# Eight cores, four attention and expert layers: second attention's key turns, value products and output turns take other places, and two value products of the fourth attention move behind its head

### Which function is being tuned?

```python
# second attention: 32 heads of 8, over 128 context rows per batch
q, k, v = x @ Wq.T, ctx @ Wk.T, ctx @ Wv.T      # split into heads
q, k = rmsnorm(q), rmsnorm(k)
out = softmax(q @ k.T * 8 ** -0.5) @ v
# third attention: one head, keys and values are the context itself
out = softmax(mask(x @ ctx.T / 16)) @ ctx
# fourth attention: 2 heads of 128, no softmax
Q, K, V = x @ Wh, ctx @ Wh, ctx @ Wh
A = maximum(abs((Q @ K.T / sqrt(128) * decay).sum(over batches)), 1)
out = relu(x @ wg) * groupnorm(A @ V) @ wo
# after each: x = x + out, then x = x + experts(layernorm(x))
```

### Which lines change?

The key turns of the last four batches leave the first expert layer and stand at the start of the second attention, each with a bank of its own; their copies stand after the query's root on ScalarE. The first scores wait for all key copies. The value product of the last batch stands behind the first two score units, the copy of its bank behind the first exponential, and value banks are 4 and 7 instead of 4 and 5. Both output turns of the first half stand between the last two mixings, and the last mixed copy is on VectorE instead of ScalarE. The last two value products of the fourth attention leave the third attention, where two idle products take their place, and stand before and after the fourth's token turn. The counts of idle products change for the turns 2 and 6.

```diff
-TURNS_AFTER = [[], [0], [1], [2], [3]]
+TURNS_AFTER = [[], [0], [1]]
+LATE_TURNS, LATE_TURN_BANKS = [2, 3], {2: 0, 3: 1}
...
-WARM_TURN = [0, 0, 5, 0, 1, 1, 3, 1]
-WARM_TURNED = [1, 1, 1, 1, 1, 0, 1, 1]
-WARM_QUERIES, WARM_GROUP_NORM = 1, 2
+WARM_TURN = [0, 0, 2, 0, 1, 1, 0, 1]
+WARM_TURNED = [1, 1, 1, 1, 1, 0, 0, 1]
+WARM_QUERIES, WARM_WEIGHTS, WARM_GROUP_NORM = 1, 2, 2
...
+        def turned_keys_bank(w):
+            return LATE_TURN_BANKS.get(w, X_BANK)
+
...
-        V3_BANKS = [1, 3, 1, 3]
+        V3_BANKS, VALUE_BANKS = [1, 3, 1, 4], [4, 7]
...
@@ key_turns (TensorE)
-                else:
+                elif w not in LATE_TURNS:
                     pe.wait_ge(kt_ready, w)
                 for k in range(K):
                     for t in range(2):
-                        last = pe.transpose(ps[:, X_BANK, (2 * k + t) * P:(2 * k + t + 1) * P],
+                        last = pe.transpose(ps[:, turned_keys_bank(w), (2 * k + t) * P:(2 * k + t + 1) * P],
                                             kf[:, 2 * w + t, k * P:(k + 1) * P], ident[:, :])
@@ experts (TensorE)
-                    pe.wait_ge(v3_ready, 4)
+                    pe.wait_ge(v3_ready, 3)
@@ attend1 (TensorE)
-                pe.wait_ge(kt_ready, B // 2)
+                for w in LATE_TURNS:
+                    key_turns(w)
                 turn(2)
...
                 last.then_inc(qnt_ps, 1)
-                values(B - 1)
...
-                    if u >= 2:
+                    if u < 2:
+                        pe.wait_ge(kt_ready, B // 2)
+                    else:
                         pe.wait_ge(sk_ready, 2 * (u - 1))
...
-                    if u == 0:
-                        pe.wait_ge(vo_ready, B // 2 + 2)
+                    pe.wait_ge(vo_ready, B // 2 + max(1, w - 1))
...
                     if u < len(UNITS):
                         scores(u)
-                    if u > LAST_UNIT:
-                        output_turn(0, u - LAST_UNIT - 1)
+                    if u == 1:
+                        values(B - 1)
                     if u >= 2:
                         mix(u - 2)
+                    if u == LAST_UNIT + 1:
+                        for r in range(2):
+                            output_turn(0, r)
@@ attend2 and retain (TensorE)
                 pe.transpose(ps[:, 5, 0:P], ex[:, :], ident[:, :]).then_inc(ept_ps, 1)
-                for b in (6, 7):
-                    values3(b)
+                stay_busy(WARM_WEIGHTS)
...
                 last.then_inc(g3_ps, 1)
+                values3(6)
                 turn(6)
+                values3(7)
                 pe.wait_ge(g3_ready, 1)
@@ ScalarE
             act.activation(q_y[:, :], qss[:, :], ACT.Abs_reciprocal_sqrt, bias=rms_eps[:, :], scale=1.0 / HD1).then_inc(qrs_ready, 1)
+            for w in LATE_TURNS:
+                key_copy(w)
             values(0)
             table(ACT.Exp)
-            values(1)
             for u in range(len(UNITS)):
...
+                if u == 0:
+                    values(1)
...
             mixed_copy(1, 0)
-            mixed_copy(1, 1)
...
             values3(2)
-            values3(3)
             experts(2)
...
             copy(g3[:, :, :].rearrange("p h d -> p (h d)"), ps[:, 5, 0:D]).then_inc(g3_ready, 1)
+            values3(3)
@@ attended (VectorE), after the first half's products with the reciprocals
+                    if c == 0:
+                        mixed_copy(1, 1)
```

More of the change, by code:

```diff
@@ L755, in values @@
                 def values(b):
-                    last = project(ps[:, 4 + (b - B // 2) // 2, b % 2 * D:(b % 2 + 1) * D], lambda k: kv_w[:, k, D:2 * D],
+                    last = project(ps[:, VALUE_BANKS[(b - B // 2) // 2], b % 2 * D:(b % 2 + 1) * D], lambda k: kv_w[:, k, D:2 * D],
                                    lambda k: ct[:, k, keys(b)])
@@ L763, in attend1 @@
                     values(b)
-                stay_busy(WARM_QUERIES)
+                stay_busy(WARM_QUERIES, bank=UP_BANK + 1)
                 pe.wait_ge(qn_ready, 1)
@@ L917, in key_copy @@
                 copy(kt[:, :, 2 * w * P:2 * (w + 1) * P],
-                     ps[:, X_BANK, :].rearrange("p (k t) -> p k t", k=K)).then_inc(kt_ready, 1)
+                     ps[:, turned_keys_bank(w), :].rearrange("p (k t) -> p k t", k=K)).then_inc(kt_ready, 1)
             def mixed_copy(c, r):
@@ L1056, in values @@
                 copy(vo[:, b:b + 2, :, 0:G4].rearrange("p b g e -> p (b g) e"),
-                     ps[:, 4 + i, :].rearrange("p (g e) -> p g e", e=G4)).then_inc(vo_ready, 1)
+                     ps[:, VALUE_BANKS[i], :].rearrange("p (g e) -> p g e", e=G4)).then_inc(vo_ready, 1)
             first_groups(1)
```

### What did one profiled run look like?

The page is one execution under the profiler, slowest core; times in us unless marked ns, Lnnn a source line. Parts: engine busy times, 40 slices in busy tenths (PEclk is TensorE's granted clock), DMA queues, the critical chain, the costliest instruction groups (busy, mean ns, idle before and its releaser), DMA issues.

```text
span 164.1 us, 2942 instructions; the slowest of 8 cores (163.0 to 164.2 us)
## 1 busy us (share of the span) xinstructions
PE 156.1 (95%) x1066; PEld 124.9 (76%) x1066; DVE 107.5 (66%) x288; ACT 90.9 (55%) x169; POOL 25.9 (16%) x31
## 2 busy tenths in 40 slices
PE   7899989999998989999999999999999999999993
PEld 6674447678887879989966887888889976778992
DVE  4538964645678946858955789898648947465501
ACT  5225353488976857579686194858469432202420
POOL 2601204120139971000010100000000010110000
PEclk9999999999999999999999999999999999999999
DMA  5899999973795500039992029999999561000000
GB/s 75 221 353 330 318 321 340 312 276 121 215 313 170 206 0 4 0 104 296 278 303 81 0 58 324 270 306 351 313 337 384 161 196 59 6 0 0 0 0 32
DMA packets 9573, 30.48 MB, mean 186 GB/s; under 512 B 1484, under 2 KB 3543, under 8 KB 8024
## 3 DMA queue, kind: packets, MB, share of 16 engines
q1 hardware_dynamic: 9414, 30.30, 58.1%
q10 hardware_dynamic: 146, 0.01, 0.1%
HBM read 30.17 MB, written 0.13 MB: 185 GB/s over the span
## 4 chain that ended last, share of the span: by engine, by line
PE 75%; DVE 12%; DMA 5%; issue 2%; ACT 2%; SPq 1%; POOL 0%; DVEq 0%; ACTq 0%
PE ps L680 21%; PE ps L696 18%; PE ps L542 6%; DMA ct<-ctx_t 5%; PE ps L688 5%; PE ps L554 3%; PE ps L799 3%; PE ps L781 3%; PE ps L519 2%; PE ps L595 2%; PE ps L744 2%; PE ps L526 1%; PE ps L809 1%; DVE minus_means L1196 1%; DVE work L1188 1%
## 5 line engine op out<-in xcount | busy, mean ns | idle before, releaser
L904 ACT ACTIVATE high_ring<-up_ring 128x1024 fp32r<-128x1024 f32 (+5 forms) x36 | 30.1, 886 | 7.1 <-DMA up_ring<-w_in 7.1
L696 PE MATMUL ps<-down_ring,ht 128*128 128x256 f32 (+1 forms) x138 | 32.9, 380 | 0.0
L1283 DVE TENSOR_TENSOR low_ring<-up_ring,high_ring 128x1024 fp32r<-128x1024 f32 (+4 forms) x30 | 28.7, 995 | 0.0
L680 PE MATMUL ps<-high_ring,xt_h 128*128 128x512 f32 (+5 forms) x72 | 27.3, 384 | 0.0
L696 PEld LDWEIGHTS ps<-down_ring,ht 128*128 128x128 f32 (+1 forms) x138 | 24.7, 190 | 3.1 <-issue 0.3
L680 PE MATMUL ps<-low_ring,xt_h 128*128 128x512 f32 (+5 forms) x72 | 25.2, 356 | 0.0
L680 PE MATMUL ps<-high_ring,xt_l 128*128 128x512 f32 (+5 forms) x72 | 19.8, 356 | 0.0
L481 POOL TENSOR_TENSOR rstd<-var_eps,mhalf 128x1 f32<-128x1 f32 x8 | 4.7, 590 | 93.9 <-DVE var_eps L1146 82.7
L990 ACT ACTIVATE s_act<-ps,rstd 128x512 f32<-128x512 f32 (+5 forms) x18 | 10.8, 601 | 13.4 <-PE ps L680 13.2
L680 PEld LDWEIGHTS ps<-high_ring,xt_h 128*128 128x128 f32 x72 | 13.6, 189 | 1.7
L680 PEld LDWEIGHTS ps<-low_ring,xt_h 128*128 128x128 f32 x72 | 13.6, 189 | 1.7
(11 more groups left out here) (219 smaller groups left out, 232.6 us busy)
## 6 DMA issues: line engine op xcount, KB each, us to landing
up_ring<-w_in SPq DMA_DIRECT2D x11, 1024.0 KB, 9.7
down_ring<-w_in SPq DMA_DIRECT2D x12, 512.0 KB, 9.4
down_ring<-w_in SPq DMA_DIRECT2D x4, 384.0 KB, 7.4
up_ring<-w_in SPq DMA_DIRECT2D x2, 768.0 KB, 13.0
ct<-ctx_t SPq DMA_DIRECT2D x2, 512.0 KB, 8.2
cn<-ctx_n SPq DMA_DIRECT2D x1, 1024.0 KB, 12.9
up_ring<-w_in SPq DMA_DIRECT2D x2, 512.0 KB, 12.8
rest_w<-rest_in SPq DMA_DIRECT2D x1, 1024.0 KB, 14.8
```

The source lines that it names most:

```text
L680: last = pe.matmul(dst, src[:, k, :], half(g, a, a + group.width), start=p == 0, stop=p == len(parts) - 1)
L696: last = pe.matmul(ps[:, Y_BANK, 0:D], ht[0:size, g % 2, a:a + P], down_ring[0:size, slot, c * D:(c + 1) * D], start=first and c == 0, sto ...
L904: return act.activation(dst, src, ACT.Copy)
L1283: last = dve.tensor_tensor(low_halves(g, a, b), weights(g, a, b), highs(g, a, b).bitcast(F32), ALU.subtract)
```

### How fast was the old version?

| what | value |
|---|---|
| time, median of 3 runs | 167.07 us (166.79 to 167.18) |
| the profiled execution's own time | 166.22 us |
| its span, slowest core (core 4) | 164.2 us |
| spans of the eight cores | 163.0 to 164.2 us |
| mean granted TensorE clock of the cores | 0.979 to 1.000 |
| TensorE busy (PE) | 156.1 us, 95% |
| VectorE busy (DVE) | 107.5 us, 66% |
| ScalarE busy (ACT) | 90.9 us, 55% |
| chain that ended last | PE 75%, DVE 12%, DMA 5% |

### What was expected?

The prediction took TensorE as nearly always the releaser, so it summed what leaves its chain of waits: 0.67 + 0.25 + 0.4 - 0.2 = 1.1 us gained, giving 165.9 us, range 165.1 to 166.9.

### Faster or slower?

Faster: a run takes 1.3% less time than it did.

| what | before | after |
|---|---|---|
| time, median of 6 runs | 167.12 us (166.40 to 167.59) | 164.56 us (164.37 to 166.21) |
| ratio, 95% interval | | 0.9874 (0.9837 to 0.9911) |
| span, slowest core | 164.2 us (core 4) | 162.7 us (core 5) |
| TensorE busy | 156.1 us, 95% | 154.5 us, 95% |
| idle products, records on TensorE | 54 | 44 |

Some later executions, of the kernels in the experiments and of the kernel before beside them, ran slower on two or more cores, at a granted clock near 0.83 on the slowest, and took 186 to 188 us; no number here uses them.

A forecast was written before the change was run, and what follows sets the result against it.

The forecast's parts named there:

- the largest term: Head of the second attention: two key turns leave TensorE's chain between the last down products; gain 0.67 us.
- the last mixings: End of the second attention: only TensorE's order changes, and the copy moved to VectorE was already due; 0 us.
- the key turns moved to the head of the second attention: Two turns of 0.44 us go behind the down products; the token turn loses 0.21 of 0.88; gain 0.67 us.
- the fourth attention: Two value products replace idle products; the second is 0.22 us longer and delays the next products; loss 0.2 us.
- the value product behind the scores: Second attention: last value product moves behind two score units; scores start earlier, 0.15 us taken back; gain 0.25 us.
- The first step: Second attention: without the last value product ahead of them, the first scores could start about 0.4 us earlier.
- The second: Second attention: behind two score units the last value product fills a wait for VectorE; no separate size given.
- Third attention: Without two value products (0.89 us) beside the weights' copy, context could start near 88.85 instead of 89.25; gain 0.4 us.
- The rival that would have made the kernel slower: Second attention: late key and value copies on ScalarE delay scores and exponentials about 1.2 us; near 167.6 us; slower 0.10.

### Why the prediction fell short

The direction was right, and so was the largest term's mechanism: the key turns left TensorE's chain of waits. Four terms of the sum were off: the last mixings, put at nothing, gave 0.34 us; the key turns moved to the head of the second attention gave 0.87 instead of 0.67; the fourth attention lost 0 instead of 0.2; and the value product behind the scores, counted as a gain of 0.25, cost 0.17. Three were too low and one too high: the gain of 0.25 that did not come stood in for gains that had been left out, which was luck. From the turn of the hidden units in the first expert layer's third group (the hidden turn below) to the last sum on VectorE, the change gains 1.59 us (124.28 to 122.69 us, median of the cores).

The times fell by more, 2.6 us by the medians and 2.1 by the ratio (1.5 to 2.7). With 1.59 us alone the time would have been near 165.5 us, inside the range; what put it below 165.1 was not attributed and stays open. It need not belong to the change. The part ahead of the hidden turn is not touched by it, and the cores reach that turn between 36.0 and 37.3 us before the change and between 35.9 and 37.2 us after it in the two profiled executions, which differ by 1.69 us (166.22 and 164.53). The changed kernel with only the last value product put back ahead of the scores takes as long from that turn to the last sum (122.63 us), yet its times were 165.50 to 166.03 us.

**Main cause: key turns out of the first expert layer, 0.87 us.** Two key turns of 0.44 us each stood on TensorE between the last down products. Behind those products they stand where TensorE had nothing to do but idle products while VectorE normed the tokens. With this part alone put back, the way from the hidden turn to the query transposes took 10.80 us again instead of 9.93 (10.81 before), and the last sum came 0.88 us later. The prediction took 0.21 us off, because eight transposes and two idle products last 1.32 us where five idle products had lasted 1.11. That step failed: the idle products did not set when the token turn began. VectorE did. Its norm starts when the last down product is done, and the turn's weight load follows 1.09 us later in both kernels; before the change that load waited 0.20 us for VectorE behind the last idle product, on all eight cores. A chain that is followed back through TensorE shows the idle products there, though the norm ran beside them and ended last.

**The last value product behind two score units: a loss of 0.17 us, forecast as a gain of 0.25.** The prediction had the first scores start about 0.4 us earlier once the product no longer stood ahead of them, let it fill a wait for VectorE behind two score units, and took 0.15 us back for copies on ScalarE. The first step held in the main: 0.3 us. The second failed: without the product the wait there is 0.57 us, no longer than the 0.56 us ahead of the first scores, and the product takes 1.06 us of the chain there. The third scores began at 50.20 us, 0.64 us after VectorE had scaled the first unit (49.56); with the product put back ahead of the scores they began 0.13 us after it. So the product holds what stands behind it by 0.5 us in the new place, and by 0.3 in the old. With it alone back ahead of the scores, the first mixing came 0.18 us earlier relative to the query transposes. Neither place is free. The copies on ScalarE do not stand in the chain here.

**Last mixings: 0.34 us, forecast as 0.** The prediction said that only the order changes on TensorE. That step failed: the order was worth 0.28 us. Two mixings and two output turns side by side took 2.11 us where the four blocks in turn took 2.40. With the order alone put back, the stretch from the sixth mixing to the copy went from 2.55 us to 2.83, the value before the change. The trace lists mixings with weights of 128x64, transposes with 128x128, and the change left two fewer switches between them, about 0.14 us for each. The gap goes with the shape here: four transposes between down products, whose weights are 128x128 too, took 0.44 us, and between mixings 0.59. The waits that the blocks begin with do not explain it, for the blocks that stand side by side have kept theirs. The Trainium skill, "TensorEngine Tiling (Array Packing)", Tiling Modes, says that changing the tiling mode drains TensorE; the trace agrees in direction with these 0.14 us, though no row shows what TensorE does in the gap. The copy that moved to VectorE is left with 0.06 us: the stretch behind it went from 1.80 to 1.74 us, and to 1.75 with only the order put back.

**Third attention: 0.45 us, forecast as 0.4.** Right, for the reason given: two value products held the context product although the copy of its weights was done. From the transpose of the weights to the context product it took 0.77 us, and 1.22 with the products put back.

**Fourth attention: 0, forecast as a loss of 0.2.** One of the two value products is 0.22 us longer than the idle product whose place it took behind the token turn, and the prediction let it delay the next products. That step failed: the first weight load of those products comes 1.97 us after the fourth attention's first product, with the value products there and with them put back in the third attention. With them put back TensorE waited 0.16 us ahead of that load. The load follows the end of VectorE's copy of the first token half (0.29 us) by 0.11 to 0.12 us in both, so VectorE released it, and the longer product stands in the wait. It is the main cause's mistake again, a filler taken for the pace.

The parts sum to 0.87 - 0.17 + 0.34 + 0.45 = 1.49 us; the 0.10 us that are left to 1.59 are of the size of the steps between cores in the third expert layer.

The rival that would have made the kernel slower, late key copies on ScalarE, did not come about: they were done 1.36 us before the first scores.

### What carries over to other kernels?

Idle products in a chain of waits are no work: the row that shows who released the instruction behind them tells how much real work fits in their place, here 0.2 us more than they took themselves, at two places. A product moved out of one wait has to fit into the next: here 0.87 us left a wait of 0.56 us for one of 0.57 and cost more there than in its old place. Put blocks of TensorE that use one shape of weights side by side where the data allow it.

### What had not been expected of the hardware

Alternating blocks of 128x64 mixings and 128x128 transposes cost about 0.14 us for each switch that could be avoided (2.83 us against 2.55 for the same products), while transposes between products with weights of their own shape cost nothing beyond their own 0.44 us. Stretches of the same instructions agree over the cores to 0.02 us while the cores' starts of the same stretch differ by 1.3 us, so that gains of 0.1 to 0.3 us were read from stretches and could not be told apart by the times.
